# First attention of a two-layer kernel: order of the key copies, the query copies and the weight maxima

**Profiler page.** One profiled execution on the slowest core, in us unless ns is written; L12 is line 12 of the kernel. 1 busy time (PEld: TensorE's weight loads), 2 busy tenths in 40 slices (PEclk: granted clock), 3 DMA queues, 4 the chain that ended last, 5 costly groups with the idle time before them and its releaser, 6 DMA issues.

```text
span 798.4 us, 12007 instructions
## 1 busy us (share of the span) xinstructions
PE 676.3 (85%) x4229; PEld 542.2 (68%) x4235; DVE 510.6 (64%) x1041; ACT 416.1 (52%) x779; POOL 249.6 (31%) x276
## 2 busy tenths in 40 slices
PE   0789999861899999999398999999999799799975
PEld 0588777651777777769296888978887387566542
DVE  3886677366565665625768777467775535677684
ACT  2604466444465565533228777468786532455543
POOL 2000642133132222107306747228373001122232
PEclk9988899775899999999599999999999999999997
DMA  8563943398667556569410133222368962111000
GB/s 249 207 231 110 328 122 85 106 387 310 226 204 249 166 170 192 170 223 291 127 31 5 58 83 76 62 49 62 93 195 222 367 229 74 53 54 40 14 14 30
DMA packets 80988, 119.09 MB, mean 149 GB/s; under 512 B 40649, under 2 KB 61053, under 8 KB 77345
## 3 DMA queue, kind: packets, MB, share of 16 engines
q1 hardware_dynamic: 77793, 109.80, 42.8%
q0 software_dynamic: 3136, 8.53, 4.2%
HBM read 97.24 MB, written 27.62 MB: 156 GB/s over the span
## 4 chain that ended last, share of the span: by engine, by line
PE 53%; issue 15%; DVE 12%; ACT 7%; POOL 5%; DMA 5%; ACTq 1%; SPq 0%; DVEq 0%; POOLq 0%
PE PS L148 12%; PE PS L150 11%; PE PS L149 11%; PE PS L1302 3%; PE PS L1363 3%; PE PS L1479 3%; POOL wraw L898 3%; PE PS L1664 3%; ACT w_hi L951 2%; DMA raw<-wkv_in 2%; DMA yg<-ys_scratch,slots 2%; PE PS L1687 1%; PE PS L1346 1%; DVE xt_lo L1720 1%; POOL yg L862 1%
## 5 line engine op out<-in xcount | busy, mean ns | idle before, releaser
L898 POOL TENSOR_TENSOR wraw<-wraw,rinv 128x361 f32<-128x361 f32 (+1 forms) x104 | 80.6, 788 | 104.8 <-DVE rinv L1883 104.0
L1726 DVE TENSOR_TENSOR w_lo<-w,w_hi 128x1408 fp32r<-128x1408 f32 x40 | 64.8, 1621 | 39.4 <-ACT w_hi L951 39.4
L1040 ACT ACTIVATE wraw<-PS,nmx 128x361 f32<-128x361 f32 (+1 forms) x104 | 58.6, 565 | 23.4 <-DVE nmx L1890 20.8
L1890 DVE TENSOR_REDUCE nmx<-PS 128x1 f32<-128x361 f32 (+1 forms) x104 | 54.5, 527 | 22.5 <-PE PS L150 22.0
L926 POOL TENSOR_TENSOR wraw<-gs,us 128x352 f32<-128x352 f32 (+1 forms) x28 | 26.7, 955 | 133.7 <-ACT gs L1217 106.4
L855 POOL DMA_INDIRECT xb<-xn_scratch,rows x20 | 35.0, 1751 | 103.2 <-PE PS L1274 100.1
L1893 DVE TENSOR_TENSOR pt_lo<-PS,pt_hi 128x384 fp32r<-128x384 f32 (+1 forms) x104 | 55.3, 532 | 14.3 <-ACT pt_hi L1046 13.3
L951 ACT CAST w_hi<-w 128x1408 fp32r x40 | 54.7, 1369 | 18.2 <-issue 9.9
L148 PE MATMUL PS<-w_hi,xt_hi 128*128 128x352 f32 x160 | 56.9, 356 | 6.0 <-DVE xt_lo L1720 5.8
L1479 PE MATMUL PS<-ident,wraw 128*128 128x128 f32 x312 | 51.9, 275 | 4.8 <-POOL wraw L898 2.8
L1302 PE MATMUL PS<-w,ht 128*128 128x512 f32 (+1 forms) x120 | 54.9, 593 | 0.6 <-DVE ht L1738 0.6
(11 more groups left out here) (274 smaller groups left out, 1854.8 us busy)
## 6 DMA issues: line engine op xcount, KB each, us to landing
w<-w_in SPq DMA_DIRECT2D x20, 768.0 KB, 5.7
w<-w_in SPq DMA_DIRECT2D x8, 1408.0 KB, 11.3
fq_raw<-foldq_in SPq DMA_DIRECT2D x6, 1088.0 KB, 8.1
cx_raw<-tile_scratch SPq DMA_DIRECT2D x6, 1024.0 KB, 5.1
ys_scratch<-yb SPq DMA_DIRECT2D x20, 256.0 KB, 5.7
ctx_scratch<-ctxo SPq DMA_DIRECT2D x24, 192.0 KB, 1.9
fp_raw<-foldp_in SPq DMA_DIRECT2D x6, 640.0 KB, 5.2
wraw<-wup_in SPq DMA_DIRECT2D x12, 256.0 KB, 4.3
```

The lines of the kernel that those rows point to most:

```text
L898: pool.tensor_tensor(P1[slot][0:rows, 0:NK], P1[slot][0:rows, 0:NK], rinv[0:rows, jj, t:t + 1].broadcast_to((rows, NK)), ALU.mult).then_in ...
L1040: act.activation(P1[weights_slot(m, t)][r, 0:NK], PS[r, scores_bank(m, t), 0:NK], ACT.Exp, bias=nmx[r, jj, t:t + 1], accum_out=rsum[r, jj, ...
L1726: dve.tensor_tensor(WL[which][:, :], w12_of(dve_wlo.e, which), WH[which][:, :].bitcast(F32), ALU.subtract) \
L1890: dve.tensor_reduce(nmx[r, jj, t:t + 1], PS[r, scores_bank(m, t), 0:NK], AX.X, ALU.max, negate=True).then_inc(C["max"], 1)
```

**Timings so far.**

| | before |
|---|---|
| time, median of 3 runs | 797.82 us (792.22 to 800.08) |
| profiled execution, its own time | 800.24 us |
| its span | 798.4 us |
| mean granted TensorE clock | 0.936 |
| TensorE matmul busy | 676.3 us (85%) |
| VectorE busy | 510.6 us (64%) |
| ScalarE busy | 416.1 us (52%) |
| GpSimd busy | 249.6 us (31%) |
| TensorE busy from 34 to 43 us | 4.36 of 9.00 us, clock 0.91 |
| from 43 to 60 us | 16.17 of 17.00 us, clock 0.85 |
| from 70 to 80 us | 8.42 of 10.00 us, clock 0.60 |

**Computes.**

```python
def _L0_xattn_ref(q, latent_kv, Wq, Wkv_expand, Wout):   # 16 heads of 32
    qp = q @ Wq.T
    k, v = jnp.split(latent_kv @ Wkv_expand.T, 2, axis=-1)
    ...
    scores = jnp.where(causal, qh @ kh.T * inv_sqrt_d, finfo.min)
    return (softmax(scores) @ vh) @ Wout.T

def _quant_dequant(v, axis):
    scale = jnp.max(jnp.abs(v), axis=axis, keepdims=True) / 127.0
    scale = jnp.maximum(scale, 1e-8)
    return jnp.clip(jnp.round(v / scale), -127, 127) * scale

x = x + _L0_xattn_ref(_layernorm(x), ctx_512, ...)
...
w1q = _ste(w_gate_up, axis=-1)     # 2816 rows of 512
w2q = _ste(w_down, axis=-1)        # 512 rows of 1408
```

**Patch.** On ScalarE the split of the fourth set of weights moves from ahead of the key copies to between its second and third. ScalarE copies all query groups, in order, and the exponentials of batch 1 stand ahead of batch 0's copies of the turned weights. On VectorE the four key copies come directly after the third subtraction, the fourth subtraction next, and the first four sets of maxima after it. The maxima and the shift of batch 1's scores stand before weight set 6. Sets 7 and 8 and the scales stand behind batch 0's normalisation, and the table of scales is turned in batch 1 instead of batch 0. TensorE's waits follow these orders; before the first scores it needs eight of ScalarE's copies and four of VectorE's.

```diff
@@ ScalarE
-            act_split(3)
             def act_add(n):
...
                 act_attn0_pt(act, n)
                 if n > 0:
                     act_attn0_oh(act, n - 1)
-                else:
+                if n == 1:
                     act_scale_rows()
                 if n >= LAG0:
                     act_add(n - LAG0)
-                if n < B - 1:
+                if 0 < n < B - 1:
                     act_attn0_exp(act, n + 1, 1 - j)
...
+            act.wait_ge(A["wlo"], 2)
+            act_attn0_project(act, 0)
             act.wait_ge(A["wlo"], 3)
-            for g in range(0, 3 * MT0 + 1, 2):
-                if g == 2 * MT0:
-                    act.wait_ge(A["wlo"], 4)
+            act_attn0_project(act, 2)
+            act_split(3)
+            act_attn0_project(act, 4)
+            act_attn0_project(act, 6)
+            act.wait_ge(A["wlo"], 4)
+            for g in range(2 * MT0, 3 * MT0 + 2):
                 act_attn0_project(act, g)
             act.wait_ge(A["vones"], 3)
             act_attn0_exp(act, 0, 0)
             act_attn0_project(act, 4 * MT0 - 2)
+            act_attn0_project(act, 4 * MT0 - 1)
+            act_attn0_exp(act, 1, 1)
@@ TensorE
-                wait(pe, A["qsb" if before % 2 == 0 else "ksb"], before // 2 + 1)
+                if before >= 2 * MT0:
+                    wait(pe, A["qsb"], MT0 + before - 2 * MT0 + 1)
+                else:
+                    wait(pe, A["qsb" if before % 2 == 0 else "ksb"], before // 2 + 1)
...
-                pe.wait_ge(A["qsb"], 8)
-                pe.wait_ge(A["ksb"], 8)
+                pe.wait_ge(A["qsb"], 3 * MT0)
...
-                if g == 1 and n == 0:
+                if g == 1 and n == 1:
                     pe.wait_ge(W["sc"], 4)
...
-            pe.wait_ge(A["qsb"], 6)
-            pe.wait_ge(A["ksb"], 6)
+            pe.wait_ge(A["qsb"], 2 * MT0)
+            pe.wait_ge(A["ksb"], MT0)
...
-                if first:
-                    pe.wait_ge(A["ksb"], 8)
+                if n == 1:
                     turn_scales()
@@ VectorE
             split(2)
-            dve_maxima(0)
-            dve_maxima(1)
-            for g in range(1, 3 * MT0, 2):
-                if g == 3:
-                    split(3)
-                dve.wait_ge(A["wlo"], 3 if g == 1 else 4)
+            dve.wait_ge(A["wlo"], 3)
+            for g in range(1, 2 * MT0, 2):
                 dve_attn0_project(dve, g)
-                if 3 <= g < 3 * MT0 - 1:
-                    dve_maxima((g + 1) // 2)
+            split(3)
+            for n in range(4):
+                dve_maxima(n)
             dve_attn0_max(dve, 0, 0)
             dve_attn0_shift(dve, 0, 0)
-            dve_attn0_project(dve, 3 * MT0 + 1)
+            dve_maxima(4)
+            dve_maxima(5)
+            dve_attn0_max(dve, 1, 1)
+            dve_attn0_shift(dve, 1, 1)
             dve_maxima(6)
-            dve_attn0_project(dve, 3 * MT0 + 3)
-            dve_maxima(7)
-            dve_maxima(8)
-            dve_scales()
...
-                if not last:
+                if not last and not first:
                     dve_attn0_max(dve, n + 1, 1 - j)
...
-                if not last:
+                if not last and not first:
                     dve_attn0_shift(dve, n + 1, 1 - j)
                 dve_attn0_norm(dve, n)
+                if first:
+                    dve_maxima(7)
+                    dve_maxima(8)
+                    dve_scales()
```

**Outcome.** Slower: a run takes 0.57% more time than it did.

The changed kernel takes 800.65 us (median of 20 executions, 798.47 to 806.26); the kernel before takes 797.79 us (20 executions, 792.22 to 800.16). The medians are 2.9 us apart. The ratio is 1.0057, with a 95% interval of 1.0039 to 1.0075: the change costs about half a per cent. (A ratio is formed from all runs of both kernels and is not exactly the quotient of their medians.) The profiled execution of the changed kernel took 806.26 us, with a span of 804.5 us. It is the longest of its 20, so its trace is read for where things happen, and the size of a whole effect is taken from medians.

The account below looks back on a forecast made before the run. VectorE was taken to bound the kernel where the change begins; of about 8 us won by TensorE's projections, GpSimd's first set would let through 95.35 minus 92.4, about 3 us, giving 794.8 us, range 789 to 799.5.

Parts of the forecast that it names:

- Key and query projections sooner: Before the first scores: VectorE copies keys right after its third subtraction, so TensorE ends its projections about 8 us early.
- The gain meets the chain of the scales: At ScalarE's first rounding step in batch 2: ScalarE, arriving near 87, waits for GpSimd's first set; about 3 us gets through.
- The scales near 73 us: Behind batch 0's normalisation: the scales come near 73 us against 70.92, so GpSimd's first set ends near 92.4.
- a slack of 5.35 us: At ScalarE's first rounding step, at 95.35 in the kernel before: the margin over GpSimd's first multiplied set.
- the forecast's own sum: At ScalarE's first rounding: the gain that gets through is 95.35 minus 92.4, the end of GpSimd's first set, about 3 us.
- the way to a slower kernel: In batch 0: batch 1's exponentials push the scales more than 5.35 us later; 8 us later would mean about 800.5 us.
- After that the batches are bound by TensorE, and what follows simply moves: After ScalarE's first rounding wait: TensorE bounds the batches, so the gain of about 3 us is carried on unchanged.

**Why the prediction missed.**

The forecast was 794.8 us, a gain of 3 us. Measured were 800.65 against 797.79 us, a loss of 2.9 us. Two steps failed: the end of the scales' chain was put too early, and the clock behind the wait was counted at nothing.

- **Key and query projections sooner: right.** VectorE was said to hold up the key products with its maxima and a subtraction, and TensorE to end its projections about 8 us early. The first scores came 7.93 us sooner (47.72 against 55.65), at the full clock. Not all of this lead lasted: ScalarE was to arrive at its first rounding near 87 us and arrived at 90.94, 4.41 us ahead of before.
- **The gain meets the chain of the scales: right.** The forecast named ScalarE's first rounding step, in batch 2 and ahead of batch 3's exponentials, as the place where the gain would be held. ScalarE stood there for 6.16 us, waiting for GpSimd.
- **The scales near 73 us: wrong by 3.5 us.** They came at 76.55. ScalarE's new order puts batch 1's exponentials ahead of batch 0's copies; TensorE waited 4.23 us for them and then ran batch 0's product in 5.43 us, at the lower clock. In the kernel before this product took 5.21 us, but the scales did not stand behind it; now VectorE's last two sets of maxima, 4.06 us of work, stand behind its normalisation. The turning by TensorE came 1.23 us after the end of the scales, since it stands in batch 1 behind that batch's transposes and batch 2's scores. From the store to GpSimd it took 13.95 us, as before (13.90). So the first set was ready 7 us later instead of 2.4: a slack of 5.35 us became a lateness of 1.75 us against the kernel before. By the forecast's own sum this alone gives about 799.6 us. The forecast had named this as the way to a slower kernel, and gave it too little weight.
- **"After that the batches are bound by TensorE, and what follows simply moves": wrong.** A lateness of 1.75 us grew to 6.37 us two batches on. Behind ScalarE's wait TensorE stood idle for 3.15 us until batch 3's exponentials came, and for 1.64 us more until the copies of its turned weights, which stood behind another rounding step. Its granted clock was 0.50 from 103 to 113 us, through batch 3's product, which took 5.43 us instead of 2.93. The two periods from batch 2's product to batch 4's were 10.88 us longer than undisturbed ones; idling is 4.79 us of that at most, and the rest came with the lower clock. The forecast counted the wait and nothing for the clock after it.

The main cause of the measured loss is this wait, with the lower clock that goes with it. With GpSimd's first multiplication left out, which takes the wait away and touches nothing else on the path, the changed kernel took 795.51 us, 5.1 us less; the same edit gave nothing in the kernel before (797.66 against 797.73 us). With the last two sets of maxima, the scales and their turning moved forward, and all work kept, it took 795.59 us. In both, batch 3 kept the full clock. Neither is clear of the kernel before (ratios 0.9992 and 0.9985, with intervals that contain 1): without the wait the loss is gone, and a gain is not shown. Batch 0's new wait delays the scales, but it does not explain the loss by itself: with batch 1's exponentials put back behind batch 0's copies, and that wait so undone, the kernel still took 799.46 us. ScalarE then waited 3.96 us at its rounding and began it 3.95 us sooner than in the kernel before, yet batch 4's product came 1.69 us later, after a batch 3 at the lower clock.

What stays open is the size. In the profiled executions the two kernels without the wait begin the mixture of experts 9.6 and 8.3 us sooner than the changed kernel (195.29 and 196.58 against 204.89), while the medians differ by 5.1 us. Two executions of the kernel before differed by 3.40 us at that same point (200.01 and 196.61), so single traces can account for part of it. The changed kernel's second execution, at 801.80 us near its median, stood at 204.58 there, so the longest of its runs is not the reason. How much is chance was not measured.

The Trainium skill, in "TensorE: Matmul & The Clock Gate", section "HAM oscillation — how this bites in real kernels", says that a wait in the middle of a kernel can let TensorE's clock fall, so that the work behind it starts at half rate. Batch 3 agrees: in the three traces in which ScalarE's rounding waits there (6.16, 3.73 and 3.96 us) its product took 5.43 us, and in the five without a wait 2.93 or 2.94.

**What to carry to other kernels.**

Before a gain early in a pipeline is counted, look for the first instruction downstream that waits for another chain, read its slack from the trace, and ask what the change does to both sides; here one side came 4.4 us sooner and the other 7 us later. Work moved behind a later stage ends after that stage's own waits, so its new end is the stage's end in the new kernel and not its own length added to the old place. And a wait that idles TensorE can cost the clock of the next batch as well: here 4.79 us of idling came with 10.88 us of longer periods.

**What the runs showed of the hardware.**

The clock also fell with TensorE busy. With batch 1's exponentials put back, TensorE's windows were:

```profile
60.00:65.00 5.00, 4.67 (x52) 0.99 0.32 105
65.00:70.00 5.00, 4.99 (x47) 0.50 0.00 2
70.00:75.00 5.00, 4.81 (x38) 0.50 0.74 243
75.00:80.00 5.00, 5.00 (x20) 0.50 0.65 172
80.00:85.00 5.00, 4.14 (x24) 0.80 0.79 248
```

The columns are length, TensorE's busy time, granted clock, DMA share and GB/s. The longest idle stretch from 60 to 65 us, ahead of the fall, was 0.33 us. What ran there were transposes of 100x100, scores and the product with 33 columns. The lower clock lasted until past 80 us. From batch 1's product to batch 2's it took 15.03 us, against 11.82 in the changed kernel and in the kernel before; of 6.72 us of lead on the changed kernel 3.51 were left. In the changed kernel and in that with the scales early the clock was low in the same part of the kernel, from about 65 us. Taking away TensorE's wait of 4.23 us in batch 0 therefore did not keep its clock; why it fell was not tested.

The Trainium skill, in "TensorE: Matmul & The Clock Gate", section "Why this matters for your kernels", advises avoiding idle gaps between bursts of matmuls to keep the throughput up. Batch 3 of the changed kernel agrees, with 3.15 and 1.64 us of idling ahead of its slow product. The fall near 65 us does not come from such a gap: TensorE had been busy for 4.67 of the 5 us before it.
